# A two-layer graph network: 51 groups of edges, not 30, counted during the messages, and sums that take turns

### What is the reference?

```python
h = relu(layernorm(x))
node = bn(relu(h @ W_node))
edge = bn(relu(edge_attr @ W_edge))                  # 4 -> 96 channels
msg  = bn(relu(concat([h[src], h[dst], edge]) @ W_msg))
x = x + segment_sum(msg, dst) + node                 # first layer
h = relu(layernorm(x))
f = segment_sum((h @ W_gcn)[src] * norm, dst)        # second layer
x = x + relu(f @ W1) @ W2
```

### Which lines change?

- 51 of the 120 groups are counted in the message stage (three interleaved series, every seventh group), one group in 15 steps and not 26. Of these 15 steps seven take two tiles, seven take one and one takes none. The second tile has its own place in the order of each engine.
- The second layer counts the other 69 groups and loads 51 stored ones. In a group's 21 tiles, the sums of the counted group take 12 tiles (4 to 15); those of a stored group take the last five and the next four. Before, the former took 14, and the latter two whole groups out of three. Sums, placing and adding of both kinds are moved accordingly.
- Each of the four parts of a stored matrix has its own load semaphore and is reloaded as soon as its blocks are multiplied, not when the whole group is.
- A guard term is added to a slot column before the stages (two small VectorE operations).

```diff
-EARLY = 26
+EARLY = 15
+STREAMS = 3
-        self.early = [g for g in range(3, self.counted, 4)][:self.SV // EARLY]
+        self.early = [g for r in range(STREAMS) for g in range(2 * r + 1, self.counted, 7)]
...
+        def early_tile(k, second):
+            e, m = k // EARLY, k % EARLY
+            if not 0 <= e < NE or m == EARLY - 1 or (second and m % 2 == 0):
+                return None
+            j = m + m // 2 + second
+            return e, j, e * GT + j
...
                         edge_product(pe, i, k)
+                        early_counts(pe, MT * i + k, 0)
                         fold_blocks(pe, *msgs.earlier(i, k, 6))
                         message_product(pe, *msgs.earlier(i, k, 2))
-                        early_counts(pe, MT * i + k)
+                        early_counts(pe, MT * i + k, 1)
                         sum_edges(pe, *msgs.earlier(i, k, 4))
...
-                        early_keep(act, MT * i + k - 1)
+                        early_keep(act, MT * i + k - 1, 1)
                         early_store(act, MT * i + k - 1)
                         edge_relu(act, *msgs.earlier(i, k, 1))
                         message_relu(act, *msgs.earlier(i, k, 3))
+                        early_keep(act, MT * i + k, 0)
                         square(act, *msgs.earlier(i, k, 3))
...
-                        early_onehots(dve, MT * i + k + 1)
+                        early_onehots(dve, MT * i + k + 1, 0)
                         accumulate(dve, *msgs.earlier(i, k, 3))
+                        early_onehots(dve, MT * i + k + 1, 1)
...
-        BJ = 7
+        LQ, EQ = 12, 9
+        J_SUM, J_PART, J_PLACE, J_ADD = 4, 18, 19, 1
+        E_SUM, E_PART, E_PLACE, E_ADD = J_SUM + LQ, 6, 7, 10
+        runs = [r for r in range(ND) if (r + 1) * NE // ND > r * NE // ND]
...
         def early_load(sp, e):
-            if e >= 1:
-                sp.wait_ge(h_mm, e)
-            at = 0
-            for n, home in homes:
-                sp.dma_start(home.bitcast(BF16)[:, 0:n * QS], adj_tab[e, :, at * QS:(at + n) * QS]).then_inc(h_land, 16)
-                at += n
+            for p, (n, home) in enumerate(homes):
+                if e >= 1:
+                    sp.wait_ge(h_mm, 4 * (e - 1) + p + 1)
+                at = ends[p] - n
+                sp.dma_start(home.bitcast(BF16)[:, 0:n * QS], adj_tab[e, :, at * QS:(at + n) * QS]).then_inc(h_land[p], 16)
...
-                            if 1 <= w <= ND and j >= BJ:
-                                group_sums(pe, w - 1, j - BJ)
-                            if w % 3 >= 1 and w // 3 < NE:
-                                early_sums(pe, w // 3, (w % 3 - 1) * GT + j)
+                            if 1 <= w <= ND and J_SUM <= j < J_SUM + LQ:
+                                group_sums(pe, w - 1, j - J_SUM)
+                            if w in runs and j >= E_SUM:
+                                early_sums(pe, runs.index(w), j - E_SUM)
+                            if w - 1 in runs and j < J_SUM:
+                                early_sums(pe, runs.index(w - 1), GT - E_SUM + j)
```

More of the change, by code:

```diff
@@ L61, in __init__ @@
         self.counted = self.NG - TAIL
-        self.early = [g for g in range(3, self.counted, 4)][:self.SV // EARLY]
+        self.early = [g for r in range(STREAMS) for g in range(2 * r + 1, self.counted, 7)]
+        assert len(self.early) % STREAMS == 0 and len(self.early) * EARLY <= self.SV
         self.late = [g for g in range(self.counted) if g not in self.early]
@@ L265, in gnn_kernel @@
         slotcol = pre_f[:, 2 * NG + 1:2 * NG + 2]
+        past = pre_f[:, 2 * NG + 2:2 * NG + 3]
         slots_chk = sT[:, 0:TD]
@@ L410, in _ @@
                 link(dve.tensor_scalar(slotcol, slotcol, float(C), None, ALU.add))
+                link(dve.tensor_scalar(past, pcol[:, :], float(QS - C), -4.0 * N, ALU.is_ge, ALU.mult))
+                link(dve.tensor_tensor(slotcol, slotcol, past, ALU.add))
                 link(dve.tensor_scalar(grel[:, :], bank[0][:, 0:NG], slotcol, None, ALU.add))
@@ L924, in gnn_kernel @@
         two_e = sdeg[:, GT:2 * GT].bitcast(I32)
-        NEB = (NE + 1) // 2
+        NEB = NE // STREAMS
         dst_e = dflat[:, 0:TD].rearrange("p (g j) -> p g j", j=GT)
@@ L1134, in add_window @@
             dve.tensor_tensor(cols, cols, ps_f(k), ALU.add).then_inc(s_add.sem, 1)
-        def early_tile(k):
-            g, j = k // EARLY, k % EARLY
-            return (g, j, g * GT + j) if 0 <= g < NE and j < GT else None
+        def early_tile(k, second):
[4 more added lines that the diff above has]
+            return e, j, e * GT + j
         def early_keys(dve, k):
@@ L1159, in early_keys, with early_onehots @@
             link(dve.tensor_copy(lows[:, e % 2, :], two_e))
-        def early_onehots(dve, k):
-            tile = early_tile(k)
+        def early_onehots(dve, k, second):
+            tile = early_tile(k, second)
             if tile is None:
@@ L1169, in early_onehots, with early_counts @@
             dve.tensor_scalar(low_e[:, n % 2, :], iota_le, lows[:, e % 2, j:j + 1], None, ALU.is_equal).then_inc(n_oh, 1)
-        def early_counts(pe, k):
-            tile = early_tile(k)
+        def early_counts(pe, k, second):
+            tile = early_tile(k, second)
             if tile is None:
@@ L1182, in early_counts, with early_keep @@
             ins.then_inc(n_mm, 1)
-        def early_keep(act, k):
-            tile = early_tile(k)
+        def early_keep(act, k, second):
+            tile = early_tile(k, second)
             if tile is None:
@@ L1196, in early_store @@
         def early_store(act, k):
-            tile = early_tile(k)
+            tile = early_tile(k, 1)
             if tile is None or tile[1] != GT - 1:
@@ L1394, in _ @@
                     pe.wait_ge(sel_ok, 1)
-                    for b in range(2):
+                    for b in range(STREAMS):
                         gs = d.early[b * NEB:(b + 1) * NEB]
-                        ins = pe.matmul(bank[6 + b][:, 0:len(gs) * GT].rearrange("p (n j) -> p n j", j=GT), ones[0:1, :],
-                                        dst_e[0:1, gs[0]:gs[-1] + 1:4, :], start=True, stop=True)
+                        ins = pe.matmul(bank[5 + b][:, 0:len(gs) * GT].rearrange("p (n j) -> p n j", j=GT), ones[0:1, :],
+                                        dst_e[0:1, gs[0]:gs[-1] + 1:7, :], start=True, stop=True)
                     ins.then_inc(n_first, 1)
@@ L1434, in _ @@
                     dve.wait_ge(n_first, 1)
-                    for b in range(2):
+                    for b in range(STREAMS):
                         gs = d.early[b * NEB:(b + 1) * NEB]
-                        ins = dve.tensor_tensor(rel_e[:, b * NEB:b * NEB + len(gs), :], dst_e[:, gs[0]:gs[-1] + 1:4, :],
-                                                bank[6 + b][:, 0:len(gs) * GT].rearrange("p (n j) -> p n j", j=GT), ALU.subtract)
+                        ins = dve.tensor_tensor(rel_e[:, b * NEB:b * NEB + len(gs), :], dst_e[:, gs[0]:gs[-1] + 1:7, :],
+                                                bank[5 + b][:, 0:len(gs) * GT].rearrange("p (n j) -> p n j", j=GT), ALU.subtract)
                     ins.then_inc(n_rel, 1)
@@ L1441, in _ @@
                     early_keys(dve, 0)
-                    early_onehots(dve, 0)
+                    early_onehots(dve, 0, 0)
                     for x in (ohT_ok, w_ok, m_pre, m_acc, s_add):
@@ L1888, in gnn_kernel @@
         w_add = sem("w_add")
-        h_land = sem("h_land")
+        h_land = [sem(f"h_land{p}") for p in range(4)]
         h_mm = sem("h_mm")
@@ L1908, in late_added @@
         def late_added(n):
-            return min(ND, max(0, (n - 6) // GT - 1))
+            return sum((w + 2) * GT + J_ADD < n for w in range(ND))
         def early_added(n):
-            return min(NE, max(0, (n - 13) // (3 * GT)))
+            return sum((r + 1) * GT + E_ADD < n for r in runs)
         def ps_tail(b):
@@ L1953, in tail_add @@
                 dve.wait_ge(t_add, b)
[L1954 to L1957, removed]
+            if late_added(n + 1):
+                dve.wait_ge(w_add, late_added(n + 1))
+            if early_added(n + 1):
+                dve.wait_ge(hw_add, early_added(n + 1))
             nodes_of = sT[0:H, bass.ds(base, W)]
@@ L2002, in group_sums @@
                     pe.wait_ge(w_add, w)
-            for h in share(HI, GT - BJ, q):
+            for h in share(HI, LQ, q):
                 ins = pe.matmul(bank[6][:, 0:C], adj[w % 2][:, h, :], t3[:, h, :], start=(h == 0), stop=(h == HI - 1))
-            if q == GT - BJ - 1:
+            if q == LQ - 1:
                 ins.then_inc(b_mm, 1)
@@ L2013, in early_block @@
                 h -= n
+        ends = [sum(n for n, home in homes[:p + 1]) for p in range(4)]
         def early_load(sp, e):
-            if e >= 1:
-                sp.wait_ge(h_mm, e)
-            at = 0
-            for n, home in homes:
```

(39 more changed lines are left out.)

### What did one profiled run look like?

The page is one execution under the profiler, slowest core; times in us unless marked ns, Lnnn a source line. Parts: engine busy times, 40 slices in busy tenths (PEclk is TensorE's granted clock), DMA queues, the critical chain, the costliest instruction groups (busy, mean ns, idle before and its releaser), DMA issues. The chain is left out here.

```text
span 5845.6 us, 118589 instructions
## 1 busy us (share of the span) xinstructions
PE 4729.8 (81%) x30926; PEld 3116.9 (53%) x30926; DVE 3858.7 (66%) x12210; ACT 4156.8 (71%) x8897; POOL 4024.7 (69%) x4115
## 2 busy tenths in 40 slices
PE   5655548888888888888887888878879899999998
PEld 4211115555555555555554555555546677777777
DVE  6677775555555555555555555555555788888886
ACT  4666646777777777776776776776743899999996
POOL 4777756777777777777777777777753666666650
PEclk9555556776676777676777777776765999999997
DMA  5544433343333334334334334334321222232322
GB/s 195 145 124 124 123 97 91 96 115 99 96 110 103 96 97 118 95 96 117 95 96 118 97 95 118 96 97 117 97 83 35 79 98 91 86 99 77 99 77 112
DMA packets 351255, 599.02 MB, mean 102 GB/s; under 512 B 153988, under 2 KB 221588, under 8 KB 342276
## 3 DMA queue, kind: packets, MB, share of 16 engines
q1 hardware_dynamic: 216084, 326.17, 17.7%
q0 software_dynamic: 125872, 170.41, 13.8%
q10 hardware_dynamic: 8640, 94.84, 4.0%
HBM read 438.47 MB, written 152.51 MB: 101 GB/s over the span
## 5 line engine op out<-in xcount | busy, mean ns | idle before, releaser
L972 POOL DMA_INDIRECT gbuf<-a_tab,src_i x2688 | 2610.1, 971 | 837.7 <-issue 775.3
L1072 DVE TENSOR_TENSOR pre<-psum,gbuf 128x384 f32<-128x384 f32 x806 | 448.8, 557 | 1381.7 <-issue 717.2
L1059 PE MATMUL psum<-rhs,lhs 128*128 128x96 f32 x6448 | 1223.9, 351 | 0.0
L1059 PEld LDWEIGHTS psum<-rhs,lhs 128*128 128x128 f32 x6448 | 1098.5, 256 | 1.9 <-issue 1.7
L1927 POOL DMA_INDIRECT sq<-t_tab,src_i x704 | 749.6, 1065 | 392.0 <-PE psum L1983 345.0
L1103 PE MATMUL psum<-msg,oh 128*128 128x388 f32 x1612 | 948.2, 681 | 0.0
L1080 ACT ACTIVATE msg<-pre 128x384 f32<-128x384 f32 x806 | 420.3, 522 | 646.9 <-DVE pre L1072 598.2
L1983 PE MATMUL psum<-x_all 128*128 128x294 bf16 x3780 | 767.1, 291 | 62.3 <-DVE x_all L1974 24.6
L1113 ACT ACTIVATE x_all<-psum 32x97 f32<-32x97 f32 x3224 | 773.2, 240 | 29.6 <-PE psum L1103 1.0
L1973 DVE TENSOR_SCALAR x_all<-x_all,dstrel 128x588 bf16<-128x588 f16 x1890 | 704.4, 373 | 89.4 <-PE psum L1983 59.4
L1180 PE MATMUL psum<-x_all 128*128 128x294 bf16 x1260 | 344.4, 365 | 380.5 <-DVE x_all L1169 377.9
(11 more groups left out here) (232 smaller groups left out, 7086.1 us busy)
## 6 DMA issues: line engine op xcount, KB each, us to landing
adj_tab<-x_all ACTq DMA_DIRECT2D x60, 1543.5 KB
gbuf<-a_tab,src_i POOLq DMA_INDIRECT x3224
x_all<-dst_row SPq DMA_DIRECT2D x806, 64.0 KB
x_all<-attr_parts SPq DMA_DIRECT2D x807, 36.0 KB
x_all<-attr_parts SPq DMA_DIRECT2D x403, 72.0 KB
x_all<-adj_tab SPq DMA_DIRECT2D x30, 945.0 KB
nf<-adj_tab SPq DMA_DIRECT2D x30, 882.0 KB
spilled<-gbuf SPq DMA_DIRECT2D x134, 192.0 KB, 1.9
```

The source lines that it names most:

```text
L972: g.indirect_dma_start(gbuf[:, k % 4, t, :], None, a_tab[:, :], bass.IndirectOffsetOnAxis(ap=src_i[:, first + t:first + t + 1], axis=0)).t ...
L1059: ins = pe.matmul(ps_m(k)[:, t, :], lhs[:, k % 2, t * TILE:(t + 1) * TILE], rhs[:, k % 2, :], start=True, stop=True)
```

### What were the times without the change?

| what | before |
|---|---|
| median of three runs | 5854.65 us |
| the profiled execution, its span | 5847.28 us, 5845.6 us |
| gathers of the message stage, first to last start | 888.7 to 4316.8 us |
| TensorE, ScalarE, VectorE, GpSimd busy | 81%, 71%, 66%, 69% of the span |
| stores of counted groups | 60 of 1543.5 KB |

### Did it help?

The edit saved 2.5% of the run time.

The kernel takes 5707.01 us, the median of four runs (5704.28 to 5713.05), against 5855.83 us before. The ratio is 0.9746, with a 95% interval of 0.9734 to 0.9758: 149 us less.

The account below looks back on a forecast made before the run. It took GpSimd's gathers to bind the messages and TensorE the second layer; -145 us there, +35 for staging stalls and +30 for dearer gathers gave about -80 us, 5775 us, with 5690 to 5940 us 8 times in 10.

Parts of the forecast that it names:

- What binds the messages: Message stage: GpSimd's gathers bind, 556 us for 435 with almost only issue time between; TensorE about 83% busy.
- 35 us for the stalls at the staging buffer: Message stage: buffer wanted about 6 us after its stores, which take about 11; ScalarE stands some 5 us in every 64.
- 3.6 us a step of 4.26: Message stage: ScalarE's 2.6 us of own work a step and 1.4 tiles at 0.666 us fit in the step.
- A tile was charged 0.666 us: Message stage: ScalarE's time for each counted tile, 1.4 tiles a step.
- strongest way to a slower kernel: Messages: ScalarE cannot catch up, 51 groups lose 5 us each; stage 250 us longer, kernel near 5960; slower by over 0.2%: 0.26.
- 30 us for dearer gathers: Message stage: added one-hots make gathers dearer, costing another 30 us.
- its own price: Message stage: a gather runs at 0.951 us where nothing is counted and 0.973 where it is.
- 145 us from the second layer: Second layer: TensorE decides; without counts for 441 tiles, the 1890 tiles fall from some 1225 us to 1080.
- 0.26 was taken: Second layer: TensorE's counts, 310.7 us scaled to busy time, are 0.26 us a tile, 115 us for 441 tiles.
- 38 was left for it: Second layer: TensorE 1042 us busy, and 1080 us with a few per cent of waits.
- That the loads land in time: Second layer: loads of stored groups grow from 30 to 51 and are expected to land in time.

### Why was the prediction right in direction and range, and short in size?

The prediction took 145 us off the second layer, put 35 us on the messages for stalls at the staging buffer and 30 us for dearer gathers, and so said 80 us less, between 5690 and 5940 us. It became 149 us less; 5707 us lies near the lower end.

The main cause of the 149 us is that 441 tiles are counted where the gathers set the pace and no longer where TensorE does. The second layer fell from 1227.5 to 1056.5 us, while the message stage grew only from 3428.1 to 3455.2.

**What binds the messages: right.** The prediction said that GpSimd's gathers do, and that the other engines have room. With half the rows gathered, the message stage before fell from 3428 to 2667 us and the changed one from 3455 to 3165; 498 us of added work and stalls show there, of which the full gathers hide all but 27.

**35 us for the stalls at the staging buffer: wrong.** The step was that ScalarE stands some 5 us at each stored group, with little left to catch up. The stalls are there: 169.4 us in all, 6.3 us at each of 27 groups. What failed is the step from a stall of ScalarE to a longer stage: GpSimd's waits for a free buffer rose only from 43.6 to 48.6 us, so 5 us stand where 35 were put. The gather buffers are four steps of 4.29 us deep, some 17 us, and ScalarE had more room than reckoned. Its work was put at 3.6 us a step of 4.26 (the terms given, 2.6 us and 1.4 tiles of 0.666, make 3.5). Between 2000 and 2556 us, with 1.4 tiles a step, it was 427.0 us over 131 steps, 3.3 us. A tile was charged 0.666 us, the mean duration of its copy; over the whole stage ScalarE's busy time rose by 170 us for 441 tiles, 0.39 us each. The durations of its instructions rose by 282 us in sum, from 2574.7 to 2857.2; they overlap, by 160 us before and by 272 after. The Trainium skill's page "Perfetto Trace Analysis" states under "Optimizing Scalar/DVE Operations", of the overhead in each instruction, that the profiled latency holds about twice the part for which the engine is busy, since the other half overlaps with the next instruction. This trace agrees that the ends overlap: in the second layer before, a copy lasts 667 ns, and ScalarE is busy for 604 ns a tile.

The forecast's strongest way to a slower kernel was that each of the 51 groups loses its stall and the stage grows by 250 us. With the full gathers it did not happen. With half the rows gathered the stalls grew to 327.6 us at 50 groups, the greater part of the 498 us there: the gathers hide them, they are not absent.

**30 us for dearer gathers: near in size, its reason not shown.** All 2688 gathers took 2610.1 us before and 2632.2 after, 22 us more, most of the 27. The prediction blamed VectorE's added one-hots. (By its own price, 0.022 us over 2688 gathers for 630 tiles, 441 more would have cost 41 us.) With half the gathers, the added one-hots and stores together did not make a gather dearer (0.978 us before, 0.977 after). Neither was tried apart, so the cause stays open.

**145 us from the second layer: the mechanism right, the size short.** TensorE decided, as forecast: it is busy for 97% of the new stretch, ScalarE for 86%. The 441 tiles freed 136.9 us of its busy time, 0.31 us a tile where 0.26 was taken (0.34 against the kernel with the new order and 30 groups); the price came from scaling the matmuls' durations, which overlap, to the busy time, and so spread the overlap evenly over all kinds. The kinds do not overlap alike: with the new order and 30 stored groups, 13 matmuls in a stretch of counts alone kept TensorE busy for 2.32 us, and 55 with sums among them for 3.00 us. How the 0.31 us divide is not shown. The idle time fell to 32.5 us, where 38 was left for it. The sum is 171 us.

**That the loads land in time: right.** Stored matrices grew from 30 to 51, DMA from 86 to 163 GB/s, and no wait of TensorE for them shows in the trace.

**What the prediction did not see** is that neither part gains alone. With the new order and 30 stored groups the kernel took 5863.3 us, 13 more than the 5850.4 of before that was timed beside it: in tiles without sums ScalarE was full, and TensorE stood for 23% to 31% of the time. With 51 groups counted in the messages and 90 counted in the second layer all the same, it took 5870.4 us, 20 more. By the code, the order earns its place by fitting 51 sets of stored sums among 69 counted groups: the old one gave a stored group two whole groups of every three, and had room for 23. With 51 it leaves 18 groups of nine bare tiles (162 tiles), where with 30 it leaves 60 (540). What another order would do was not tried.

So the sum was off by 26 us in the second layer and by 38 us in the messages (30 of stalls, 8 of gathers), both to the same side; 5 us elsewhere went the other way. That leads from the forecast 80 us to the 139 of the profiled executions.

### What carries over to other kernels?

Move work from a stage where an engine that it needs is the limit to one where another engine sets the pace; what it costs there is read from what the limiting engine does, not from the busy time added. A stall of another engine is looked for in the limiting engine's waits: here stalls of 6.3 us, with buffers of some 17 us between, added 5 us of waits for 169 us of standing. Where two kinds of work share steps, check each kind of step by itself; here tiles of counts alone were held by ScalarE, and those with sums by TensorE.

### What did the runs show of the hardware?

TensorE's busy time in the messages fell from 2828 to 2510 us although 882 matmuls of 294 columns were added. The granted clock of the stage, a mix of 1.2 and 2.4 GHz, rose from 0.72 to 0.83 of the higher one, and one matmul of the message product fell from 349 to 312 ns (between 2000 and 2556 us, before and after):

```profile
L1059 PE MATMUL psum<-rhs,lhs 128*128 128x96 f32 x1046 | 197.4, 349 | 0.0
...
L1064 PE MATMUL psum<-rhs,lhs 128*128 128x96 f32 x1051 | 169.8, 312 | 0.0
```

With 51 groups counted in the messages and the second layer as before it was the same, 2504 us at 0.83. What TensorE did otherwise is that it got more to do in nearly the same time, 12606 matmuls in 3455 us, not 11724 in 3428. With half the rows gathered, the kernel before did nearly the same matmuls (11686) in 2667 us, and the granted clock was 0.91. The Trainium skill's page "TensorE: Matmul & The Clock Gate" puts it so, in "What's actually happening": "the default state is throttled, and activity releases the throttle." The traces agree, with 0.72, 0.83 and 0.91. In a stage that another engine holds, then, a busy share of TensorE of 83% was no sign that it was nearly full.

Bursts of loads in the second layer reached 386 GB/s in a stretch of 3 us, at a DMA share of 1.03, while TensorE was busy all through (after):

```profile
core 0: us, PE busy (x) PEld busy (x) DVE busy (x) ACT busy (x) POOL busy (x), PEclk, DMA share, GB/s
5012.00:5015.00 3.00, 3.00 (x57) 2.67 (x54) 2.44 (x10) 2.37 (x5) 1.98 (x3) 1.00 1.03 386
```
